# Decoder block on one core: the first step's constant channels inside the rotation loop, the running sums' copies in two steps, the skip coefficients behind the first weights

## What was changed

POOL fills the constant channels of sequence 0 ahead of its rotation of sequence 13, and waits for that to end; those of sequence 1 follow the last rotation, no longer behind dcoef. The first pass of POOL's core loop then only scales the values of sequence 0. The turns and copies of the running sums are halved: PE turns the first half after sequence 11 and the second after 12, ACT copies them after 12 and 13. DVE makes the skip coefficients after the weights of sequence 0 and the rotated channels of sequence 1, where it made them before these two.

```diff
--- before.py
+++ after.py
@@ -303,9 +303,24 @@
             gp.wait_ge(s["pad_set"], 5)
             gp.tensor_tensor(mb[0:nr], hb_r, hbs_r, ALU.add).then_inc(s["mb_ready"], 1)
 
+            def constant_channels(n):
+
+                gp.wait_ge(s["rotT_ready"], n + 1)
+                due(gp, s["vc_ready"], 2 * n - 2)
+                due(gp, s["gram_psum"], n - 1)
+                rows = slice(2 * ROT, D)
+                gp.tensor_tensor(kq[rows, :, n % 2, :].rearrange("p (k h) s -> p k h s", k=2),
+                                 rotT[rows, :, n, :].unsqueeze(2).broadcast_to([D - 2 * ROT, 2, H, S]),
+                                 hb_col[rows].unsqueeze(3).broadcast_to([D - 2 * ROT, 2, H, S]), ALU.add)\
+                    .then_inc(s["kqp_ready"], 1)
+
             def rotate(g, first):
                 for b in range(QUAD):
                     n = QUAD * g + b
+                    if n == B - 3:
+                        gp.wait_ge(s["rot_ready"], 2 * n)
+                        constant_channels(0)
+                        gp.wait_ge(s["kqp_ready"], 1)
 
                     gp.wait_ge(s["dot_ready"], n + 1)
                     if first and b == 0:
@@ -324,18 +339,6 @@
 
             quads(gp, rotate)
 
-            def constant_channels(n):
-
-                gp.wait_ge(s["rotT_ready"], n + 1)
-                gp.wait_ge(s["rot_ready"], 2 * B)
-                due(gp, s["vc_ready"], 2 * n - 2)
-                due(gp, s["gram_psum"], n - 1)
-                rows = slice(2 * ROT, D)
-                gp.tensor_tensor(kq[rows, :, n % 2, :].rearrange("p (k h) s -> p k h s", k=2),
-                                 rotT[rows, :, n, :].unsqueeze(2).broadcast_to([D - 2 * ROT, 2, H, S]),
-                                 hb_col[rows].unsqueeze(3).broadcast_to([D - 2 * ROT, 2, H, S]), ALU.add)\
-                    .then_inc(s["kqp_ready"], 1)
-
             def scale_values(n):
 
                 gp.wait_ge(s["zv_ready"], n + 1)
@@ -366,7 +369,8 @@
                 gp.tensor_tensor(nmr[:, quad], mv[:, 1, quad, 0], rstd[:, 1, quad], ALU.mult).then_inc(s["nmr_ready"], 1)
                 gp.wait_ge(s["nmr_ready"], g + 1)
 
-            constant_channels(0)
+            gp.wait_ge(s["rot_ready"], 2 * B)
+            constant_channels(1)
             gp.wait_ge(s["c_ready"], 1)
             gp.wait_ge(s["dcoef_ready"], 1)
             gp.wait_ge(s["memset_done"], 3)
@@ -377,7 +381,7 @@
                 if n % QUAD == 2 and n >= 2 * QUAD:
                     gp.wait_ge(s["vc_ready"], 2 * n)
                     second_factor(n // QUAD - 2)
-                if n + 1 < B:
+                if 1 <= n < B - 1:
                     constant_channels(n + 1)
                 scale_values(n)
             gp.wait_ge(s["vc_ready"], 2 * B)
@@ -523,12 +527,11 @@
                 act.activation(featT[:, QUAD * i:QUAD * i + QUAD, :].rearrange("p n s -> p (n s)"),
                                bank[6 + i % 2][0:NF, :], ACT.Copy).then_inc(s["featT_ready"], 1)
 
-            def running_kept():
-
-                for i in range(2):
-                    act.wait_ge(s["cumT_psum"], i + 1)
-                    act.activation(cumT[0:12, 8 * i:8 * i + 8, :].rearrange("p n s -> p (n s)"),
-                                   bank[6 + i][0:12, :].bitcast(BF16), ACT.Copy).then_inc(s["cumT_ready"], 1)
+            def running_kept(i):
+
+                act.wait_ge(s["cumT_psum"], i + 1)
+                act.activation(cumT[0:12, 8 * i:8 * i + 8, :].rearrange("p n s -> p (n s)"),
+                               bank[6 + i][0:12, :].bitcast(BF16), ACT.Copy).then_inc(s["cumT_ready"], 1)
 
             def turned(n):
 
@@ -543,8 +546,8 @@
                 turned(n)
                 if 2 <= n <= NQ + 1:
                     features_kept(n - 2)
-                if n == 13:
-                    running_kept()
+                if n == 12 or n == 13:
+                    running_kept(n - 12)
 
             def turned_values(n):
 
@@ -997,16 +1000,19 @@
 
             rotated_channels(0)
 
-            ve.wait_ge(s["const_ready"], 1)
-            ve.wait_ge(s["dots_ready"], NQ)
-            link(ve.tensor_tensor(sg[6][...], bcs[:, :, C1:C1 + H], bcr[:, :, 1:2].broadcast_to([128, B, H]), ALU.mult))
-            link(ve.tensor_tensor(sg[7][...], bcs[:, :, C2:C2 + H], bcr[:, :, 0:1].broadcast_to([128, B, H]), ALU.mult))
-            link(ve.tensor_tensor(sg[8][...], sg[6][...], sg[7][...], ALU.add))
-            link(ve.tensor_tensor(sg[9][...], sg[8][...], dot[:, :].unsqueeze(2).broadcast_to([128, B, H]), ALU.add))
-            link(ve.tensor_tensor(sg[10][...], sg[9][...], hbc[:, :].unsqueeze(1).broadcast_to([128, B, H]), ALU.add))
-            link(ve.tensor_tensor(sg[11][...], sg[10][...], sg[5][...], ALU.mult))
-            ve.tensor_tensor(dcoef[...], dpar[:, :].unsqueeze(1).broadcast_to([128, B, H]), sg[11][...],
-                             ALU.subtract).then_inc(s["dcoef_ready"], 1)
+            def skip_factor():
+
+                ve.wait_ge(s["const_ready"], 1)
+                ve.wait_ge(s["dots_ready"], NQ)
+                link(ve.tensor_tensor(sg[6][...], bcs[:, :, C1:C1 + H], bcr[:, :, 1:2].broadcast_to([128, B, H]), ALU.mult))
+                link(ve.tensor_tensor(sg[7][...], bcs[:, :, C2:C2 + H], bcr[:, :, 0:1].broadcast_to([128, B, H]), ALU.mult))
+                link(ve.tensor_tensor(sg[8][...], sg[6][...], sg[7][...], ALU.add))
+                link(ve.tensor_tensor(sg[9][...], sg[8][...], dot[:, :].unsqueeze(2).broadcast_to([128, B, H]), ALU.add))
+                link(ve.tensor_tensor(sg[10][...], sg[9][...], hbc[:, :].unsqueeze(1).broadcast_to([128, B, H]), ALU.add))
+                link(ve.tensor_tensor(sg[11][...], sg[10][...], sg[5][...], ALU.mult))
+                ve.tensor_tensor(dcoef[...], dpar[:, :].unsqueeze(1).broadcast_to([128, B, H]), sg[11][...],
+                                 ALU.subtract).then_inc(s["dcoef_ready"], 1)
+
             def first_sum(n):
 
                 ve.wait_ge(s["o_kept"], n + 1)
@@ -1039,6 +1045,8 @@
                     weights(n)
                 if n + 1 < B:
                     rotated_channels(n + 1)
+                if n == 0:
+                    skip_factor()
                 if 1 <= n <= B:
                     gated_values(n - 1)
                 if 5 <= n < B + 1:
@@ -1250,15 +1258,14 @@
                 pe.wait_ge(s["pr_ready"], 1)
                 pe.matmul(bank[1][:, 0:B * H], shift[:, :], sg[4][...], start=True, stop=True).then_inc(s["shift_psum"], 1)
 
-            def running_turned():
+            def running_turned(i):
 
                 pe.wait_ge(s["cumb_ready"], 1)
                 pe.wait_ge(s["featT_ready"], NQ)
-                for i in range(2):
-                    for j in range(8):
-                        tr = pe.transpose(bank[6 + i][0:12, :].bitcast(BF16)[:, S * j:S * j + S],
-                                          cumb[:, 8 * i + j].rearrange("p k h -> p (k h)"), identb[:, :])
-                    tr.then_inc(s["cumT_psum"], 1)
+                for j in range(8):
+                    tr = pe.transpose(bank[6 + i][0:12, :].bitcast(BF16)[:, S * j:S * j + S],
+                                      cumb[:, 8 * i + j].rearrange("p k h -> p (k h)"), identb[:, :])
+                tr.then_inc(s["cumT_psum"], 1)
 
             def rotated_turned(n):
 
@@ -1296,8 +1303,8 @@
                     features_turned(n - 1)
                 if n == 7:
                     running_steps()
-                if n == 12:
-                    running_turned()
+                if n == 11 or n == 12:
+                    running_turned(n - 11)
                 if n == B - 2:
                     pe.wait_ge(s["mb_ready"], 1)
                     pe.wait_ge(s["c_ready"], 1)
```

## What the kernel has to compute

```python
proj = einsum('bsd,pd->bsp', layernorm(x), W_in)      # z, v, B, C, dt, A, trap, angles
Bm = rmsnorm(B_raw) * B_norm_w + B_bias               # 4 heads x 128 channels
Cm = rmsnorm(C_raw) * C_norm_w + C_bias
phase = cumsum(angle_logits, axis=1)
Bm, Cm = rotate_pairs(Bm, phase), rotate_pairs(Cm, phase)   # the first 64 channels; the other 64 pass
alpha, beta, gamma = exp(A * dt), (1 - trap) * dt * exp(A * dt), trap * dt
# over the tokens: state = alpha * state + beta * outer(v_prev, k_prev) + gamma * outer(v, k)
y_t = einsum('bhpn,bhn->bhp', state, q_t) + D_param * v_t
out = (y / rms(y) * out_norm_w * silu(z)) @ W_out.T
```

## Baseline

| what | before |
|---|---|
| median of 3 runs | 284.15 us (283.37 to 284.89) |
| profiled execution | 282.64 us, span 280.9 us |
| DVE busy | 238.6 us (85%) |
| PE busy | 217.1 us (77%) |
| POOL busy | 173.8 us (62%) |
| ACT busy | 154.9 us (55%) |
| chain that ended last | PE 48%, DVE 24%, issue 11%, ACT 8%, POOL 5% |

### One profiled run, no edit

The page is one execution under the profiler, slowest core; times in us unless marked ns, Lnnn a source line. Parts: engine busy times, 40 slices in busy tenths (PEclk is TensorE's granted clock), DMA queues, the critical chain, the costliest instruction groups (busy, mean ns, idle before and its releaser), DMA issues.

```text
span 280.9 us, 4584 instructions
## 1 busy us (share of the span) xinstructions
PE 217.1 (77%) x1291; PEld 153.8 (55%) x1299; DVE 238.6 (85%) x598; ACT 154.9 (55%) x373; POOL 173.8 (62%) x232
## 2 busy tenths in 40 slices
PE   0587369887999999998839998499859587577472
PEld 0434135356999998988416764465636254344261
DVE  4588999888888999998877999989997897888953
ACT  1288677656454633544431446073148977689754
POOL 7031055576888888894699966489989359610110
PEclk9999859999999999999988999999999979799868
DMA  6591000000000000000000000000000000010011
GB/s 198 157 236 39 0 0 2 1 1 2 0 4 0 2 0 4 0 0 9 24 9 13 19 19 19 0 12 0 1 0 2 0 0 0 3 39 20 19 40 37
DMA packets 10864, 6.53 MB, mean 23 GB/s; under 512 B 2236, under 2 KB 10198, under 8 KB 10840
## 3 DMA queue, kind: packets, MB, share of 16 engines
q1 hardware_dynamic: 10840, 6.24, 8.0%
HBM read 5.19 MB, written 1.05 MB: 22 GB/s over the span
## 4 chain that ended last, share of the span: by engine, by line
PE 48%; DVE 24%; issue 11%; ACT 8%; POOL 5%; SPq 2%; DMA 1%; DVEq 0%; POOLq 0%; ACTq 0%
PE bank L1388 6%; PE bank L1318 5%; PE bank L1331 5%; PE bank L1274 4%; PE bank L1397 3%; PE bank L1229 3%; DVE zv L1068 3%; PE bank L1213 2%; DVE rotT L1126 2%; DVE hm L1135 2%; PE bank L1284 2%; DVE xn L786 1%; ACT kq L663 1%; PE bank L1449 1%; PE bank L1376 1%
## 5 line engine op out<-in xcount | busy, mean ns | idle before, releaser
L404 POOL TENSOR_TENSOR zv<-zv 128x512 f32<-128x512 f32 x32 | 40.3, 1282 | 7.7 <-DVE zv L965 4.2
L1388 PE MATMUL bank<-zv,upper 128*128 128x512 f32 x64 | 32.0, 622 | 5.3 <-POOL zv L404 5.2
L334 POOL TENSOR_TENSOR kq<-rotT,hb_col 64x1024 f32<-64x1024 f32 x16 | 30.3, 1895 | 4.4 <-DVE dcoef L1008 1.8
L993 DVE TENSOR_TENSOR kq<-bank,rotT 64x512 f32<-64x512 f32 x32 | 22.0, 686 | 2.9 <-PE bank L1274 2.4
L1068 DVE TENSOR_TENSOR zv<-bank,zv 128x512 f32<-128x512 f32 x32 | 20.7, 681 | 3.9 <-PE bank L1388 3.9
L565 ACT ACTIVATE dec<-bank 128x512 f32<-128x512 f32 x16 | 9.6, 597 | 25.1 <-PE bank L1286 25.1
L1397 PEld LDWEIGHTS bank<-ident,zv 128*128 128x128 f32 x128 | 17.1, 197 | 10.3 <-issue 6.3
L441 POOL TENSOR_SCALAR hdq<-hm,wsc 128x1 f32<-128x1 f32 x16 | 4.6, 287 | 28.5 <-DVE hm L1138 28.5
L315 POOL TENSOR_TENSOR rt<-bcn,feat 128x128 f32<-128x128 f32 x16 | 7.0, 440 | 22.5 <-ACT feat L517 14.0
L1388 PEld LDWEIGHTS bank<-zv,upper 128*128 128x128 f32 x64 | 11.9, 193 | 16.4 <-POOL zv L404 11.1
L617 ACT ACTIVATE zv<-bank 128x128 f32<-128x128 f32 x16 | 4.4, 274 | 29.1 <-issue 16.6
(11 more groups left out here) (249 smaller groups left out, 665.7 us busy)
## 6 DMA issues: line engine op xcount, KB each, us to landing
x<-in_x_dram SPq DMA_DIRECT2D x4, 256.0 KB, 3.7
hbs_row<-in_ctxT_dram SPq DMA_DIRECT2D x16, 64.0 KB, 2.0
out_dram<-xo SPq DMA_DIRECT2D x8, 128.0 KB, 1.8
w<-in_w_dram SPq DMA_DIRECT2D x2, 256.0 KB, 3.2
hb_row<-in_hb_row_dram SPq DMA_DIRECT2D x1, 260.0 KB
hbs_row<-in_hbs_row_dram SPq DMA_DIRECT2D x1, 260.0 KB
w_big<-in_w_big_dram SPq DMA_DIRECT2D x1, 256.0 KB
w_q<-in_w_q_dram SPq DMA_DIRECT2D x1, 256.0 KB, 3.2
```

The source lines that it names most:

```text
L334: gp.tensor_tensor(kq[rows, :, n % 2, :].rearrange("p (k h) s -> p k h s", k=2), rotT[rows, :, n, :].unsqueeze(2).broadcast_to([D - 2 * RO ...
L404: gp.tensor_tensor(outer[:, n % 2, half_, :].rearrange("p r (h e) -> p r h e", e=XE), keys[:, half_].unsqueeze(3).broadcast_to([128, XE // ...
L993: ve.tensor_tensor(kq[rows, i::2, n % 2, :].rearrange("p (k j) s -> p k j s", k=2), bank[0][side, :].rearrange("p (k j s) -> p k j s", k=2 ...
L1388: pe.matmul(bank[4 + 2 * (n % 2) + i][:, :], upper[:, :], half_.rearrange("p r d -> p (r d)"), start=True, stop=True).then_inc(s["csum_psu ...
```

## A guess before measuring

DVE and the rotations were taken to set the pace from 58 to 73 us, then PE to about 130; 0.8 + 1.5 = 2.3 us, or 2.6, taken as 2.4 us of loss, predicted 286.5 us, range 284.7 to 288.0.

## Measured

New time over old: 1.0129, so slower.

The changed kernel takes 287.28 us (median of 4 runs, 286.93 to 289.32) against 283.76 us of the kernel before (median of 4, 283.06 to 284.89). The ratio is 1.0129, with a 95% interval of 1.0092 to 1.0166: slower by 1.3%, or 3.5 us. On the profiled execution it is 287.18 us beside 282.64 us, and the spans are 285.3 and 280.9 us. In the experiments the ratios leave out single runs over 1.5% above the fastest of their kernel; with both moves put back these were three of ten.

A forecast was written before the change was run, and what follows sets the result against it.

The forecast's parts named there:

- two first causes: Start of the core stage: constant channels inside POOL's rotations, about 0.8 us on the decays; skip coefficients on DVE, about 1.5 us.
- The sum it gave, 2.3 to 2.6 us: Core stage start: 0.8 plus 1.5 us gives 2.3, or 2.6 if POOL's channels of sequence 2 come last; 2.4 taken.
- its first term: Decays ahead of the first weights: rotations end about 1.0 us later, split copies take back perhaps 0.2, so about 0.8.
- the two after it: Skip coefficients before the second weights, about 1.5 us; then POOL's channels of sequence 2, raising 2.3 to 2.6 if last.
- Of the 1.89 us of constant channels about 1.0 us stays in the rotations.: POOL's rotations: idle times of 0.50 us before sequences 13 and 15 absorb part; the last rotation ends about 1.0 us later.
- The decays come about 0.8 us later, the split copies take back perhaps 0.2.: Ahead of the first weights: the later rotation, less the copies' 0.2 us, moves them from 67.30 to about 68.1 us.
- The coefficients filled time in which DVE waited for the decays; now they add about 1.5 us before the second weights.: DVE between sequence 1's rotated channels and the second weights: 2.0 us of coefficients meet 0.49 us free, adding about 1.5.
- 2.6 us if POOL's channels of sequence 2 come last.: POOL's value scaling waits for coefficients until near 72.2 us; channels of sequence 2 end near 75.5; sum 2.6, not 2.3.
- a gain that is off the path: POOL's constant channels of sequence 1 skip a 1.77 us coefficient wait; no help, since DVE's rotated channels end later.
- From there to about 130 us the chain of waits is nearly all PE, so what is lost at the start is not won back.: Core loop from about 73 us: PE makes nearly all the chain, so the loss at the core stage's start stays.
- The strongest other way: Core stage: split copies bring decays earlier, PE's queue absorbs the coefficients; about 283.7 us, no chance of its own given.

## Looking back

### Why the prediction was right, and where its steps were off

The prediction was 286.5 us with a range of 284.7 to 288.0 and 0.71 for slower by over 0.5%; 287.28 us was measured, 1.3% slower. The direction, the place where the loss begins and its two first causes hold. The sum it gave, 2.3 to 2.6 us, matches the 2.33 us that the core loop is late at its fourth sequence, but in part by luck: a gain and a cost inside its first term were both too small, and of the two after it one was too large and the other too small. A third cost of 1.36 us, further on in that loop, was not in the sum at all. The forecast gave a loss of 2.4 us where 3.5 us was measured; that the time still lies in the range is owed to the width of the range and not to this step having been seen.

**The main cause.** The change takes apart an order in which DVE and POOL kept out of each other's way, and it puts 1.78 us of DVE work into a stretch with 0.49 us of idle time. All places here are counted from one common instruction near the end of the rotations, DVE's dot product of B and C for sequence 12 (57.23 us before, 57.97 us after). Against it the gram product (PE's kq by kq) of the last sequence comes 3.68 us late. That is, to 0.01 us, the sum of four terms:

- +1.13 us from the constant channels inside the rotation loop: with these alone put back the first weights come that much earlier.
- -0.44 us gained ahead of the first weights, which is what is left there in that same kernel. The split copies alone, applied to the kernel before, gain 0.40 us.
- +1.64 us from the skip coefficients behind the first weights, lost between the first weights and the gram product of sequence 3. With the coefficients alone put back this stretch loses nothing.
- +1.36 us from one DVE addition that POOL holds up, lost between the gram products of sequences 8 and 15. In each of two kernels in which it was not held this stretch loses 0.03 us or less.

The coefficients are the largest term, but putting them back wins only 1.0 us at the last sequence, since in front of the first weights they now cost 0.59 us. Putting back the constant channels wins 1.14 us there, and removing the hold of the addition 1.18 or 1.37 us. The last term is a DVE instruction of 0.34 us that was busy for 1.99 us beside a POOL instruction of 1.91 us. A hold of the same kind stands in the first term; how much of the 1.13 us is the hold and how much POOL's own 1.89 us, no run separates.

**"Of the 1.89 us of constant channels about 1.0 us stays in the rotations."** Mis-sized. The last rotation ended 1.77 us later (65.68 us against 63.17, less the 0.74 us by which the common instruction stands later). The prediction subtracted POOL's two idle times of 0.50 us, but these were waits for DVE, and DVE was held too: its reduction (that dot product) for sequence 13 took 2.00 us instead of 0.29, from 0.04 us behind POOL's start to 0.15 us behind its end. Only 0.12 us was absorbed; the 0.50 us ahead of the last rotation are still there in the trace after. An estimate from these rows: with an unheld reduction POOL would have started its last rotation right behind the one before, about 0.6 us earlier, so some 0.6 us of the 1.77 is the hold.

**"The decays come about 0.8 us later, the split copies take back perhaps 0.2."** The first weights came 0.69 us later. That is right in sum, from two terms of another size: with the constant channels of sequence 0 alone put back behind the rotations the first weights come 0.44 us earlier than in the kernel before, and the position in the loop costs 1.13 us where 1.0 was said. The copies alone, applied to the kernel before, brought 0.40 us there where 0.2 was said, and made the kernel a little faster: 0.9959 of its time (0.9922 to 0.9995).

**"The coefficients filled time in which DVE waited for the decays; now they add about 1.5 us before the second weights."** The mechanism holds: DVE idles for 1.86 us ahead of the first weights, and the coefficients take 1.78 us of a gap that had 0.49 us of idle time. The second weights lost 1.16 us there. The step was 0.3 us too large, mostly because the coefficients took 1.78 us and not 2.0: in the kernel before their first product took 0.46 us beside POOL's constant channels, against 0.21 us after.

**"2.6 us if POOL's channels of sequence 2 come last."** They do: POOL is idle for 4.92 us until the coefficients are there, scales twice and ends the channels at 75.90 us; the third gram product starts at 76.00. So the delay there is 2.35 us (76.00 less 57.97, against 72.91 less 57.23), 0.5 us more than at the second weights; the prediction had allowed 0.3 us for this.

**What taking the coefficients' move back gives.** With them alone back in their old place the ratio was still 1.0104 (1.0028 to 1.018), and the gram product of sequence 3 came 1.28 us late, against 2.33 with the whole change. With the constant channels back as well it was 1.0085 (1.004 to 1.013) and 1.13 us. Both kernels keep the third thing that the change did, POOL's constant channels of sequence 1 ahead of its wait for the coefficients; there a coefficient product of 0.22 us took 0.93 and 1.82 us beside them. The prediction called starting them earlier a gain that is off the path. With the coefficients behind the first weights no DVE instruction is held beside them. With both moves back the first weights come 1.12 us later than in the kernel before, and 1.52 us later than with the split copies alone, where POOL still waits for the coefficients first.

**"From there to about 130 us the chain of waits is nearly all PE, so what is lost at the start is not won back."** It is not won back, and the prediction stopped there. But the PE lines named in that row add up to 72% and not to nearly all, and DVE was close enough behind PE for one held instruction to count. At the gram product of sequence 8 the delay was 2.32 us, at that of 9 3.25, at the last 3.68. The change had also moved a wait of POOL, long met, out of the constant channels' function, so that POOL's round early in the core loop took 3.47 us instead of 3.57. POOL came earlier against DVE, and at sequence 9 its constant channels (1.91 us) began 0.08 us ahead of DVE's residual addition, which then took 1.99 us instead of 0.34 to 0.70. With that wait put back into the changed kernel the addition took 0.70 us, the gap between the two gram products fell from 4.92 to 4.00 us and the last gram product came 2.50 us late instead of 3.68. With the POOL instruction of sequence 9 replaced by a memset of the same tile, which reads nothing (0.95 us, and it leaves the channels' values out), the addition took 0.34 us although it began 0.10 us behind POOL's start, and the last gram product came 2.31 us late. So the cost is the hold, and in these traces it is a matter of which of the two starts first.

**The strongest other way** was that the split copies bring the decays earlier, PE's queue absorbs the coefficients, and the time is about 283.7 us. The first half is what the split copies alone do (0.40 us); the constant channels in the rotations undid it. The second half does not happen: with the constant channels of sequence 0 put back and the decays 0.44 us early, the coefficients behind the first weights still cost 1.63 us up to the gram product of sequence 3.

The Trainium skill, "SBUF — State Buffer", section "Who interferes with whom", states that a VectorE instruction with two SBUF inputs contends with a GpSimd instruction that reads SBUF, not with one that only writes it. The same page, section "SBUF: two separate sides", states that whichever of the two starts first has the shared pair of ports for its whole instruction. The traces agree: 2.00 and 1.99 us for DVE instructions that began just behind a POOL addition with two SBUF operands, 0.34 us beside a memset. The section on who interferes also says that a DVE instruction with at most one SBUF input, outside certain modes that use both ports, does not contend. The traces agree there too, for DVE operations with one operand in PSUM: the rotated channels took 1.40 us for the pair at 107.51 us, in the middle of POOL's constant channels, as everywhere.

### What to carry to other kernels

Before moving work of one engine, read which instructions of DVE with two SBUF operands lie beside it, and count for each the rest of the POOL instruction that it would meet; an idle time of POOL that waits for DVE absorbs little if DVE is held too. An idle stretch of DVE that "only" hides small work is worth most of its length (here 1.64 us for 1.78 us of work): what leaves it must find another one. And a change that gives a free-running engine a tenth of a microsecond a round can move it onto its neighbour many rounds later, so compare the durations of the same instruction across the whole loop, not only where the code was edited.

### What the runs showed of the hardware

- A DVE instruction with two SBUF operands that meets a running POOL instruction reading SBUF is recorded as busy for the whole wait: 2.00 us for a reduction of 128x128 of 0.29 us. It looks like work on the page (DVE 240.9 us busy instead of 238.6) and gives itself away only by its duration.
- It goes both ways, to judge by the rows. In the kernel before, POOL's scaling of values (usually 0.61 us) took 0.87 us when it began 0.03 us behind a DVE product of two SBUF operands, and DVE's addition (0.34 us when nothing is beside it), begun inside that scaling, took 0.70 us and ended 0.15 us behind it. The kernel with POOL's wait put back shows the same pair (0.88 us, 0.02 us behind). No run took one of the three away.

```profile
96.70 0.42 DVE L1035 TENSOR_TENSOR bcs<-zv 128x256 f32<-128x256 f32 x1
96.73 0.87 POOL L348 TENSOR_TENSOR zv<-zv,dcoef 128x256 f32<-128x256 f32 x1
97.05 0.70 DVE L1014 SCALAR_TENSOR_TENSOR x<-bcs,yr,x 128x128 f32<-128x128 f32 x1
```

- A POOL wait whose condition had been met since the end of the rotations cost 0.10 us each time it was executed (3.57 against 3.47 us a round). That the wait instruction itself takes it, and not its effect on what follows, was not measured apart.
